# Reordering the engines' queues of a two-sequence tower kernel, with GpSimd making group 4's state 0

## The diff under test

GpSimd makes both states of group 4, after the rms of delta; ScalarE no longer does before tile 0. Both neighbour sums are asked of TensorE at its tile 0, and ScalarE's second copy of them stands after the tanh, not before. ScalarE's block copies stand at tiles 6, 8 and 10 in place of 13, 15 and 17. The first sequence's h1, its quantization, and the six up products stand some tiles sooner. The distance between a tile's scan and its `add_up` goes from 8 to 7, 6 and 5 in the later tiles. After the last tile, the second half of `up` is clipped and rounded before the second sequence's statistics, and the first sequence's down product, with a bank for each half, stands between two runs of 18 clock-keeping matmuls in place of one run of 48. The 64-row part of the up product is padded with zero rows to 128.

```diff
@@ -73,7 +73,7 @@
     TG = D // DH
     TILES = GROUPS * TG
     VR, WR, AR, ER, CR = 3, 4, 12, 12, 4
-    AHEAD, SUM_LAG = (12, 9), 8
+    AHEAD = 12, 9
 
     LO, HI = 0.0001, 10.0
     MID, HALF = (HI + LO) / 2.0, (HI - LO) / 2.0
@@ -130,7 +130,7 @@
         wraw_hi = sb("wraw_hi", [DH, FF])
         inv_w1_row = sb("inv_w1_row", [P, FF])
         wq1_lo = sb("wq1_lo", [P, FF], bf16)
-        wq1_hi = sb("wq1_hi", [DH, FF], bf16)
+        wq1_hi = sb("wq1_hi", [P, FF], bf16)
         w2raw = sb("w2raw", [P, FC, D])
         aw2_row = sb("aw2_row", [P, D])
         raw2_row = sb("raw2_row", [P, D])
@@ -361,13 +361,17 @@
 
             return e_ps[:, 0:TG, half * S // 2:(half + 1) * S // 2].rearrange("p q (j a d) -> p q j a d", j=JB // 2, a=2)[:, :, :, a]
 
+        def down_bank(half):
+
+            return v_ps[:, TG - 1, :] if half else side
+
         def up_bank(c):
 
             return pre[1][:, 1, :] if c % 2 else side
 
-        W_ALL_BY_POOL = (1, 2, 3)
+        W_ALL_BY_POOL = (1, 2, 3, 4)
         W_AHEAD = 3
-        W_BY_ACT_AT = {1: 5, 5: 6, 9: 7, 16: 8, 19: 9, 22: 10, 25: 11, 28: 12, 31: 13, 34: 14, 37: 15}
+        W_BY_ACT_AT = {1: 5, 5: 6, 9: 7, 16: 8, 19: 9, 22: 10, 25: 11, 28: 12, 31: 13, 33: 14, 34: 15}
 
         def by_act(group):
 
@@ -415,17 +419,24 @@
             return e_ps[:, 2 + half, :].bitcast(bf16)[:, 0:S].rearrange("p (a t) -> p a t", a=2)
 
 
-        MAKE_H1_AT, STATISTICS_AT, SHIFT_H1_AT, QUANT_H1_AT, ROUND_H1_AT, XQ_AT = 8, (9, 10), 11, 14, 14, 16
-        UP_AT, SCALE_AT = (17, 18, 20, 21, 22, 23), (20, 23)
-        QUANT_AT, ROUND_AT = 21, 22
+        MAKE_H1_AT, SHIFT_H1_AT, QUANT_H1_AT, XQ_AT = 7, 11, 11, 13
+        UP_AT, SCALE_AT = (14, 15, 16, 17, 18, 19), (16, 19)
+        QUANT_AT, ROUND_AT = 19, 20
+
+        def lag(tile):
+
+            return 8 if tile < 10 else 7 if tile < 14 else 6 if tile < 18 else 5
+
+        SUM_AT = {at: [tile for tile in range(BATCH * TILES) if tile + lag(tile) == at] for at in range(BATCH * TILES)}
 
 
         FRONT_AT = {("act", -7): (("sum_squares", 1),),
-                    ("act", -3): (("copy_xsum", 0), ("copy_xsum", 1), ("clamp_last", 1)),
+                    ("act", -3): (("copy_xsum", 0), ("clamp_last", 1)),
+                    ("act", -1): (("copy_xsum", 1),),
                     ("act", 0): (("load_logarithms", 1), ("log_delta_last", 1), ("square_root", 1), ("load_gelu", 1)),
-                    ("act", 13): (("copy_lndT", 0),),
-                    ("act", 15): (("copy_lndT", 1),),
-                    ("act", 17): (("copy_lndT", 2),),
+                    ("act", 6): (("copy_lndT", 0),),
+                    ("act", 8): (("copy_lndT", 1),),
+                    ("act", 10): (("copy_lndT", 2),),
                     ("act", 20): (("weigh_start", 0),),
                     ("act", 26): (("weigh_start", 1),),
                     ("dve", 0): (("softplus", 1), ("sum_bc_last", 1), ("weigh_soft", 1)),
@@ -433,8 +444,7 @@
                     ("pe", 14): (("turn_lnd_last", 1),),
                     ("pe", 16): (("turn_lnd_last", 2),),
                     ("pe", 24): (("add_start", 0),),
-                    ("pe", 1): (("add_neighbours_last", 0),),
-                    ("pe", 3): (("add_neighbours_last", 1),),
+                    ("pe", 0): (("add_neighbours_last", 0), ("add_neighbours_last", 1)),
                     ("pe", 38): (("add_start", 1),)}
 
         block = ctx.enter_context(nc.Block())
@@ -601,7 +611,7 @@
                     pool.wait_ge(scanned, tile + 1)
                     pool.tensor_tensor(e[:, tile % ER, :], e[:, tile % ER, :], c_wide[:, group % CR, :],
                                        ALU.mult).then_inc(weighed_by_pool, 1)
-                    if tile == (GROUPS + 3) * TG:
+                    if tile == (GROUPS + 2) * TG + 1:
                         rstd_of_h1()
 
             def rstd_of_h1():
@@ -628,9 +638,10 @@
                 part = slice(half * JB // 2, (half + 1) * JB // 2)
                 pool.tensor_tensor(y[0][:, part, :], y[0][:, part, :], h1b[0][:, part, :], ALU.add).then_inc(y_done[0], 1)
 
-            for group in W_ALL_BY_POOL:
+            for group in W_ALL_BY_POOL[:-1]:
                 build_w(group)
             rms_of_delta(1)
+            build_w(W_ALL_BY_POOL[-1])
             for group in range(BATCH * GROUPS):
                 ahead = group + W_AHEAD
                 if W_ALL_BY_POOL[-1] < ahead < BATCH * GROUPS:
@@ -870,7 +881,6 @@
             for tile in range(AR):
                 make_abar(tile)
                 front(tile - AR)
-            build_w(W_ALL_BY_POOL[-1] + 1)
             for tile in range(BATCH * TILES):
                 k = tile - LAST * TILES
                 front(tile)
@@ -882,7 +892,6 @@
                     build_w(W_BY_ACT_AT[tile])
                 if k == SHIFT_H1_AT:
                     shift_h1()
-                if k == ROUND_H1_AT:
                     round_h1()
                 if k == XQ_AT:
                     copy_xqT()
@@ -893,6 +902,7 @@
                 if k == ROUND_AT:
                     round_up(0)
 
+            round_up(1)
             load_logarithms(LAST)
             for half in range(2):
                 part = slice(half * JB // 2, (half + 1) * JB // 2)
@@ -903,7 +913,6 @@
                 act.wait_ge(rstd3_done, 3 + 3 * half + 2)
                 nc.scalar.mul(rstd3[:, part], rstd3[:, part], inv_a1[:, 0:1]).then_inc(rstd3_done, 1)
             load_gelu(LAST)
-            round_up(1)
             for pair in range(PAIRS):
                 if pair < 2:
                     half = pair
@@ -938,6 +947,8 @@
                 blank(hidT[b][H:H + 1, :], 1.0)
                 blank(bcdtT[b][XR:XR + 1, :], 1.0)
             nc.vector.memset(minus_half[:, :], -0.5).then_inc(k_step, 1)
+            nc.vector.memset(wq1_hi[DH:P, :], 0.0)
+            nc.vector.memset(xqT[DH:P, 1, :], 0.0)
 
 
             dve.wait_ge(k_var, 48)
@@ -1177,7 +1188,7 @@
                 link(nc.vector.tensor_scalar(raw[part], raw[part], QP, QN, ALU.min, ALU.max))
 
             def round_weight(part):
-                quantized = (wq1_lo[:, :], wq1_hi[:, :], wq2[:, :, :])[part]
+                quantized = (wq1_lo[:, :], wq1_hi[0:DH, :], wq2[:, :, :])[part]
                 nc.vector.tensor_scalar(quantized, raw[part], MAGIC, MAGIC, ALU.add, ALU.subtract).then_inc(k_ffn, 1)
 
 
@@ -1246,7 +1257,7 @@
             def scale_first(half):
 
                 dve.wait_ge(down_mm, half + 1)
-                nc.vector.tensor_tensor(y[0][:, 2 * half:2 * half + 2, :], side[:, 0:2 * D].rearrange("p (j d) -> p j d", j=2),
+                nc.vector.tensor_tensor(y[0][:, 2 * half:2 * half + 2, :], down_bank(half)[:, 0:2 * D].rearrange("p (j d) -> p j d", j=2),
                                         down_scale[:, :].unsqueeze(1).broadcast_to([P, 2, D]), ALU.mult).then_inc(scaled, 1)
 
             for tile in range(BATCH * TILES):
@@ -1262,13 +1273,14 @@
                 if k == MAKE_H1_AT:
                     make_h1(0, 0)
                     make_h1(0, 1)
-                if k in STATISTICS_AT:
-                    statistics_of_h1(STATISTICS_AT.index(k))
+                    for half in range(2):
+                        statistics_of_h1(half)
                 if k == QUANT_H1_AT:
                     quantize_h1()
                 if k == QUANT_AT:
                     quantize_up(0)
 
+            quantize_up(1)
             make_h1(LAST, 0)
             make_h1(LAST, 1)
             for half in range(2):
@@ -1280,7 +1292,6 @@
                 for j in of_half(half):
                     last = nc.vector.bn_aggr(mv3[:, j, :], stat3[:, j, :])
                 last.then_inc(stat3_done, 1)
-            quantize_up(1)
             dve.wait_ge(xqT_mm, 1)
             for half in range(2):
                 part = slice(2 * half, 2 * half + 2)
@@ -1550,7 +1561,7 @@
 
             def up_matmul(dst, c, tokens):
                 nc.tensor.matmul(dst, wq1_lo[:, c * P:(c + 1) * P], xqT[:, 0, tokens], start=True, stop=False)
-                return nc.tensor.matmul(dst, wq1_hi[:, c * P:(c + 1) * P], xqT[0:DH, 1, tokens], start=False, stop=True)
+                return nc.tensor.matmul(dst, wq1_hi[:, c * P:(c + 1) * P], xqT[:, 1, tokens], start=False, stop=True)
 
             def up_first(c):
                 if c == 0:
@@ -1564,7 +1575,7 @@
             def up_pair(pair):
                 half, p = divmod(pair, PAIRS // 2)
                 pe.wait_ge(xqT_done, 2 + half)
-                if pair == VR:
+                if pair == VR - 1:
                     pe.wait_ge(scaled, 2)
                 if pair > VR:
                     pe.wait_ge(up_done, FC + pair - VR)
@@ -1590,10 +1601,9 @@
             def down_first(half):
                 pe.wait_ge(hq_done, FC)
                 pe.wait_ge(up_done, FC)
-                after(pe, scaled, half)
                 for j in (2 * half, 2 * half + 1):
                     for c in range(FC):
```

(24 more changed lines are left out.)

## The computation

```python
h = _L0_tok_ref(x, itok, ...)                   # 41 features a token, layernorm, GELU MLP to D = 192
h = h + _L0_attn_ref(_layernorm(h), ...)        # selective scan, N = 16 states a channel
h = h + _L0_ffn_ref(_layernorm(h), ...)         # 4-bit quantized MLP 192 -> 768 -> 192

# attn: delta = softclamp(rmsnorm(softplus(x @ W_dt @ W_dtp + b_dt)) * rms_scale)
half  = 0.5 * delta[..., None] * A;  A_bar = (1 + half) / (1 - half)
B_bar = sqrt(delta)[..., None] * B_sel[:, :, None, :] / (1 - half)
Bx    = B_bar * (0.5 * (x + x_prev))[..., None]
h_t   = A_bar * h_(t-1) + Bx                    # along the tokens
y     = sum_n(C_sel * h_t) + D_param * x
# ffn: xq = round(clip(x0 / a1, -8, 7)); x1 = gelu(xq @ wq1.T * alpha + b1)
#      hq = round(clip(clip(x1, -10, 10) / a2, -8, 7)); x2 = hq @ wq2.T * alpha2 + b2
```

## Baseline

| | us |
|---|---|
| median of 3 runs (lowest, highest) | 183.31 (182.82, 185.53) |
| profiled execution | 182.45 |
| span of its slowest core (2) | 180.6 |
| TensorE busy / VectorE / ScalarE / GpSimd | 150.0 / 131.4 / 109.3 / 99.4 |
| granted TensorE clock, 80 to 88, 88 to 96, 96 to 106 us | 0.94, 0.63, 1.00 |
| granted TensorE clock, 150 to 158.5, 158.5 to 168, 168 to 177 us | 1.00, 0.52, 0.56 |
| GpSimd busy, of 60 to 88 and of 88 to 96 us | 27.8 of 28, 2.9 of 8 |

### Profiler output for the unedited kernel

How to read it: one execution, slowest core, us unless ns; L and a number is a source line. 1 busy time by engine, 2 the same in 40 slices (tenths; PEclk the granted TensorE clock), 3 DMA queues, 4 the chain that set the end, 5 groups by cost and what they waited for, 6 DMA issues and landing times.

```text
span 180.6 us, 2904 instructions; the slowest of 8 cores (173.5 to 180.6 us)
## 1 busy us (share of the span) xinstructions
PE 150.0 (83%) x1015; PEld 120.4 (67%) x1015; DVE 131.4 (73%) x272; ACT 109.3 (61%) x220; POOL 99.4 (55%) x96
## 2 busy tenths in 40 slices
PE   7878794998993899763599999889599999798891
PEld 3547492486592789662599999878497678436281
DVE  6536669999969979297058989999987088801983
ACT  2001621497799539999749999915714495952450
POOL 6780006011069999999728999639996245102200
PEclk9999999999999699999659999999999999955558
DMA  1535780044000012211002111110100000000202
GB/s 25 124 36 146 148 143 4 6 117 116 11 0 2 0 60 64 58 56 60 0 5 57 58 61 61 58 56 6 60 0 0 4 0 2 0 0 1 90 0 87
DMA packets 8019, 8.05 MB, mean 45 GB/s; under 512 B 2802, under 2 KB 5348, under 8 KB 8004
## 3 DMA queue, kind: packets, MB, share of 16 engines
q1 hardware_dynamic: 7460, 7.82, 16.0%
q0 software_dynamic: 256, 0.03, 0.8%
q10 hardware_dynamic: 288, 0.01, 0.1%
HBM read 7.00 MB, written 0.85 MB: 43 GB/s over the span
## 4 chain that ended last, share of the span: by engine, by line
PE 49%; ACT 23%; DVE 17%; issue 6%; POOL 3%; DVEq 0%; POOLq 0%; ACTq 0%
PE banks L1497 14%; PE banks L1519 8%; ACT abar L809 7%; PE banks L1338 4%; ACT w L818 3%; PE banks L1553 3%; PE banks L1552 3%; DVE e L1200 3%; PE banks L1596 2%; ACT L683 2%; PE banks L1357 2%; POOL rstd L547 2%; PE banks L1584 2%; PE banks L1527 1%; PE banks L1333 1%
## 5 line engine op out<-in xcount | busy, mean ns | idle before, releaser
L1497 PE MATMUL banks<-bidiag,w 128*128 128x129 f32 (+1 forms) x384 | 52.7, 285 | 9.7 <-DVE e L1200 4.2
L1497 PEld LDWEIGHTS banks<-bidiag,w 128*128 128x128 f32 x384 | 48.8, 200 | 11.6 <-DVE e L1200 3.9
L602 POOL TENSOR_TENSOR e<-e,c_wide 128x512 f32<-128x512 f32 x32 | 40.7, 1290 | 15.4 <-DVE e L1200 15.3
L1200 DVE TENSOR_TENSOR_SCAN e<-banks,abar 128x512 f32<-128x512 f32 x32 | 38.9, 1215 | 14.1 <-PE banks L1497 9.4
L386 POOL TENSOR_TENSOR w<-s,bc 128x768 f32<-128x768 f32 x18 | 27.2, 1523 | 10.1 <-DVE w L380 10.1
L1519 PE MATMUL banks<-ident,e 128*128 128x128 f32 x192 | 29.1, 281 | 0.5 <-DVE lnd L1220 0.5
L1519 PEld LDWEIGHTS banks<-ident,e 128*128 128x128 f32 x192 | 22.7, 144 | 2.6 <-issue 1.4
L1200 DVE TENSOR_TENSOR_SCAN banks<-banks,abar 128x512 f32<-128x512 f32 x16 | 19.4, 1214 | 2.4 <-PE banks L1497 2.2
L818 ACT ACTIVATE w<-s,bc 128x192 f32<-128x192 f32 x48 | 17.8, 443 | 0.0
L545 POOL TENSOR_SCALAR rstd<-mv 128x4 f32<-128x4 f32 x4 | 0.8, 194 | 24.7 <-DVE mv L963 13.3
L809 ACT ACTIVATE abar<-xT_lo,abias 128x512 f32<-128x512 f32 x16 | 11.4, 712 | 0.1
(11 more groups left out here) (225 smaller groups left out, 263.0 us busy)
## 6 DMA issues: line engine op xcount, KB each, us to landing
c_wide<-c_rows SPq DMA_DIRECT2D x32, 128.0 KB, 2.9
out_h<-xn SPq DMA_DIRECT2D x4, 192.0 KB, 2.1
w2raw<-in_ffn_w2T SPq DMA_DIRECT2D x1, 576.0 KB, 9.5
e<-in_var_ids SPq DMA_DIRECT2D x2, 256.0 KB
wraw_lo<-in_ffn_w1T SPq DMA_DIRECT2D x1, 384.0 KB, 3.6
aa_row<-in_alpha_a SPq DMA_DIRECT2D x1, 384.0 KB, 9.1
wraw_hi<-in_ffn_w1T SPq DMA_DIRECT2D x1, 192.0 KB, 4.3
feat<-in_tok_table,tok_sb POOLq DMA_INDIRECT x8
```

The lines of the kernel that those rows point to most:

```text
L602: pool.tensor_tensor(e[:, tile % ER, :], e[:, tile % ER, :], c_wide[:, group % CR, :], ALU.mult).then_inc(weighed_by_pool, 1)
L1200: nc.vector.tensor_tensor_scan(e[:, tile % ER, :] if r < TG - 1 else v_bank(tile), v_bank(tile), abar[:, tile % AR, :], 0.0, ALU.add, ALU. ...
L1497: last = nc.tensor.matmul(v_bank(tile)[:, j * P:j * P + cols], w[:, group % WR, j, r].rearrange("p a d -> p (a d)"), bidiag[:, 0:cols], st ...
```

## Expected

ScalarE was taken to set the pace from about 60 to 88 us, and TensorE at half clock after the last input. 183.3 - 7 - 8 = 168 us, 8 times in 10 between 163.5 and 174.0.

## Timing with the edit

The kernel now needs 7.5% less time.

| | before | after |
|---|---|---|
| median of 4 runs, us (lowest, highest) | 183.06 (182.73, 185.53) | 168.06 (167.52, 169.51) |
| span of the slowest core in the profile | 180.6 | 166.8 |
| granted clock, mean, of the slowest core | 0.921 | 0.959 |

The ratio is 0.925 (95% interval 0.914 to 0.936): 15.0 us less. The forecast was 168.0 us.

The account below looks back on a forecast made before the run.

Parts of the forecast that it names:

- TensorE's wait of 5.2 us and the low clock behind it: From about 60 to 88 us: TensorE should lose its 5.2 us wait and most of about 3 us lost to low clock.
- Group 4's state 0, counted as a gain of 1.8 us on ScalarE: Before the logarithms: taking four products of 443 ns from ScalarE saves it 1.8 us; GpSimd gets one product of 1.5 us.
- the next limit: From about 60 to 88 us: GpSimd, fully busy and given 1.5 us more, limits next, as do VectorE's scans.
- The front as a sum of parts: About 60 to 88 us: state 0's move, joint neighbour sums and earlier tanh together start the logarithms 3.5 to 4.5 us sooner.
- I count 7 us: Total gain credited to the first stretch, from about 60 to 88 us: 7 us, not 10.
- The down product with its two scalings at 5.6 us: After the last input: the first sequence's down product and VectorE's two scalings, 162.42 to 168.02, leave the chain, 5.6 us.
- The tail at half clock, taken as given: After the last input, the chain runs on TensorE at half clock; the changes there together save 8 us.
- Padding 1.5 us: After the last input: twelve up matmuls go from 0.33 to 0.21 us each with 128 rows; 1.5 us of it counts.
- clipping 1 us: After the last input: ScalarE's rounding of 1.49 us leaves the chain, worth 1 us after the cost of VectorE's earlier clipping.

## Looking back

### Why the prediction came out right, and which steps of it didn't

The kernel went from 183.06 to 168.06 us, and 168.0 was forecast: 7 us from the front and 8 from the tail. The total is closer than its steps. "Loop" is here the time from a core's first scan to the second sequence's last h1 sum, "tail" what follows to the last sum of the output, both as the median of the eight cores of one profile: 96.8 and 26.5 us before, 88.2 and 17.3 after.

**Main cause.** Two causes of about the same size. One, in the loop, is that ScalarE's detour to the logarithms no longer holds TensorE up: with the whole front put back (GpSimd's product, the neighbour sums, the block copies) the kernel took 175.9 us, its loop 96.6 us and not 88.2, TensorE again waited 5.2 us for the first block copy, and the granted clock of 60 to 96 us was again 0.86 and not 1.00. The other is the tail, which on a typical core went from 26.5 us to 17.3, and to 16.8 where the clock was full. Of the 9.7 us down to 16.8, 3.1 are the first sequence's down product, now ahead of the second's up product (with TensorE's old order after the last tile put back, 171.4 us and a tail of 19.9 on all cores), 0.9 the padding (with it taken out, 17.7 us at full clock), 4.2 are clock, and the 1.5 that are left go to the earlier place of the last clipping and rounding, which was never put back alone.

**TensorE's wait of 5.2 us and the low clock behind it: right.** The copies' earlier place is its largest single part: with them alone put back the loop took 92.3 us, 4.1 more, TensorE waited 4.6 us, and its clock fell behind the wait (0.58 from 85 to 90 us). They pass six inputs and one `w`, where the prediction counted five inputs.

**Group 4's state 0, counted as a gain of 1.8 us on ScalarE: wrong.** It costs. With ScalarE making it again, and all else changed, the kernel took 166.2 us and the loop 86.2, 2.0 less than the changed kernel's 88.2. The prediction named GpSimd as the next limit, and credited the saving on ScalarE all the same. The scans' starts, counted from the first, show two steps. Up to the 26th the saving is there, 1.2 us; then TensorE waits for GpSimd, through whose products the changed kernel's chain of waits runs from 81 to 96 us, and at the 32nd scan nothing of it is left. GpSimd's busy time alone wouldn't have told: it is 35.8 of the 36 us from 60 to 96 us with the product and without. The loss comes at the 37th scan (62.1 us and not 60.8) and at the 42nd (69.7 and not 67.8): VectorE's clipping of the first sequence's h1 falls together with a product of GpSimd and takes 1.57 us and not 0.56 (on the one core of the other kernel where it took 1.68, the loop took 87.4 us and not 86.2), and behind it TensorE waits longer and its clock falls to 0.57 for 4 us. That these two, the clipping and the clock, carry the loss is read from the traces and not shown by a run of its own.

**The front as a sum of parts: wrong.** Put back alone, the copies cost 4.1 us, the sums 0.7, and the product gives 2.0: 2.8 together. Put back at once they cost 8.4. With the sums alone put back TensorE's wait for the copies is 0.1 us and not 5.2, so a later start of the detour reaches it only when the copies stand late too. The scans then start 3.1 us later at the 13th, and most of that is made up behind: 2.3 at the 27th, 1.3 at the 37th, 0.6 at the last.

**"I count 7 us" for the loop: too small, with a term missing.** The loop lost 96.8 - 88.2 = 8.6 us. The front, priced at 7, is worth 8.4. The first sequence's steps and the shorter distance from a scan to its sum weren't priced at all; with them put back the loop took 90.8 us, 2.6 more. The padding is worth 0.8 there. These add up to 11.8 and not to 8.6, so they are no shares of it.

**The down product with its two scalings at 5.6 us: mis-sized.** It was read at a clock of 0.52. On core 1 of the kernel before, at full clock, the same steps take 3.6 us (164.02 to 167.60), and moving the product was worth 3.1. The rest is in the clock's 4.2 us.

**The tail at half clock, taken as given: wrong.** The prediction summed a tail at half clock and expected no other. Five of eight cores ran the old tail at 0.50 for most of it and took 26.5 us, three at 1.00 and took 22.3. After the change four of eight still fell to 0.50, for 3 to 4 us, and took 17.6 us; the others stayed at 1.00 and took 16.8 or 16.9. Without the clock's 4.2 us the tail's steps gave 5.5, where 8 were forecast. What lets it fall isn't settled: the old tail behind the new loop fell for about 10 us on two of eight cores (25.4 and 25.5 us, the others 22.3), and with TensorE's order alone put back on none. One profile each is few for counts of this kind. That full clock saves 4.2 us is shown; why it is now granted for longer is not.

**Padding 1.5 us, clipping 1 us: about right together, the padding too high for the tail.** Without the padding an up matmul of the tail takes 0.21 us at full clock and not 0.11, the one with 128 rows as well as the one with 64; that was worth 0.9 us in the tail, and 0.8 in the loop, where none was counted. The Trainium skill (TensorEngine Tiling (Array Packing), Key Properties) says that a change of tiling mode drains TensorE. By that rule alternating 64 and 128 rows costs extra at every matmul; the 0.21 against 0.11 agrees. The clipping and rounding gave 1.5 us, as what is left of the sum, although the clipping now takes 2.29 us (below).

**How it came to 168 all the same.** Loop and tail of the two slowest cores lost 8.5 + 9.7 = 18.2 us, 3 more than the forecast's 15. Against it the first scan stood 4.3 us later on that core (58.5 against 54.2), and the span went from 180.6 to 166.8. Slowest cores of the other profiles have first scans between 54.5 and 60.0 us, and the median cores between 54.5 and 56.2, the changed kernel's 56.8, so most of this is a variation between executions as far as the runs tell. A part comes with the change: loop and tail are now nearly the same on every core, and mostly the one that starts last is the slowest. So the match to 0.1 us is luck: with the lead-in of before, the forecast would have been some 3 us too high.

### What to carry to other kernels

When one engine's detour holds the others up, look first at where its results are taken over, and not only at how soon it starts: moving three copies seven tiles ahead was worth more than any other single part here. Before work is given to another engine, ask whether that engine becomes the limit once the wait is gone; an idle time behind the stall (2.9 of 8 us busy on GpSimd) is a product of the stall. Where the clock differs from core to core, price a term at both levels, and try every part of a bundle alone: one of them was costing 2 us. A total doesn't say where such a cost arises; comparing the starts of the same 48 scans in two kernels does.

### What the hardware showed that I hadn't expected

VectorE's clipping over 128x1536 (one input, float32, SBUF to SBUF) takes 1.02 us when GpSimd is idle (from 135.7 us on in the changed kernel, where the first one runs). The timeline of the kernel after, with GpSimd's sum beside it (start, length):

```profile
136.49 1.02 DVE L1255 TENSOR_SCALAR up<-up,cap_up 128x1536 f32<-128x1536 f32 x1 [2.14 <-ACT up L867]
...
143.24 1.82 POOL L632 TENSOR_TENSOR soft<-lnd,down_bias 128x768 f32<-128x768 f32 x1
143.59 2.29 DVE L1255 TENSOR_SCALAR up<-up,cap_up 128x1536 f32<-128x1536 f32 x1
145.79 0.54 DVE L1228 TENSOR_TENSOR lnd<-banks,soft 128x384 f32<-128x384 f32 x1
```

The second clipping ends at 145.88, 0.82 us after GpSimd's end at 145.06. Before, it ended at 154.88 and GpSimd at 154.06: 0.82 again, with 1.19 us of length. With the first sequence's tiles put back it started at 145.68, GpSimd ended at 145.99, and it ended at 146.81: 0.82 once more. So it seems to do its work only once GpSimd's instruction is over. The Trainium skill (SBUF — State Buffer, Who interferes with whom) has it that VectorE's tensor_scalar in its two-port modes and GpSimd's instructions contend for a shared port pair, and the one that comes later blocks fully; the three ends agree. It holds VectorE for 2.29 - 1.02 = 1.27 us in the changed kernel's tail, ahead of h1; a kernel without this overlap wasn't run. The clipping over 128x768 in the loop shows the same: it starts at 119.21 us, 0.10 after a GpSimd product of 1.27 us, and takes 1.57 us. With group 4's state 0 made by ScalarE again it starts 0.01 us ahead of such a product and takes 0.56, and the product takes 1.67.
